# Preparing low-rank tables and output weights in smaller pieces beside attention, with more filling transposes

## The chip, the cores and the metric

One Trainium2 chip, all 8 cores, one launch of one program. The time is that of the slowest core, in device microseconds (us). Each core has five engines that run their own instruction streams and meet at semaphores: TensorE (PE in the rows, its weight loads PEld), VectorE (DVE), ScalarE (ACT), GpSimd (POOL) and SyncE (SP), which issues the transfers. TensorE's clock is granted by the chip at one of two levels, 1.2 or 2.4 GHz; the rows give the mean over a stretch, with 1.00 for the upper level.

## The reference, cut to what matters

```python
x = x + attn_a(layernorm(x))      # q, k clipped and layer-normed, ALiBi, causal, 32 heads of 16
x = x + ffn(layernorm(x))
x = x + attn_b(layernorm(x))      # biases, causal, 32 heads of 16
x = x + ffn(layernorm(x))         # the same weights again

def qlinear(x, q, scale, A, B):   # gate, up, down
    w = (q - 7.5) * (scale * 0.005)[:, None]
    return einsum('bsh,oh->bso', x, w) + 0.02 * (x @ A @ B)

def ffn(x):
    return qlinear(silu(qlinear(x, gate...)) * qlinear(x, up...), down...)
```

x is 4 sequences of 512 rows by 512 columns, float32; the FFN is 1376 wide and the low rank 32.

## The kernel before, in words

**Shares.** Two cores hold one sequence. The even core ("short") computes its first three tiles of 128 rows through all four stages; causal masks let it leave out the fourth. The odd core ("long") computes all four tiles through the first attention and the first FFN, since the second attention needs their keys and values, and from there on only the fourth tile's queries. So the cores have two programs of unlike stage lengths and nearly equal sums.

**Stages.** First attention, FFN, second attention, FFN; a phase switch between them (L171 to L180). Products need more than one pass: every float32 operand is split into a rounded part and a remainder (`high` on ScalarE, `low` on VectorE), and the products of the parts are summed in PSUM.

**An attention's loop.** 16 pairs of heads go through a pipeline of 20 steps (L1007). In step s, TensorE turns the keys and queries of pair s + 1 (L789), makes the scores of pair s (L853), turns the queries with their maxima of pair s - 1, makes the transposed scores of pair s - 2 (masks L821, products L837), and every second step begins or ends the product with the values of four heads (L874): it begins in even steps with the first key tile and ends in odd ones with the rest. VectorE takes the maxima of the scores (L1229), ScalarE the exponentials (L1062) and the copies of turned tiles (L1046, L1051, L1055). Each engine's order is written out by hand; two turning banks and four or five score banks are reused in that order. The first attention of a long core has three parts a step, a short core two; the second attention of a long core has one part (`step_of_one_part`, L928).

**Work placed between the steps of the first attention.** The FFN's low-rank tables are divided by the scales: VectorE makes the scales free of zeros (L1297, L1300, L1354), inverts them in eight pieces (`reciprocal_piece`, L1286), finds the largest low-rank weight (L1322; GpSimd joins the partitions, L1517), makes its scale (L1329), multiplies (`table_products`, L1363) and scales the columns (L1357). ScalarE makes three scaled half-precision copies and the rounded table (`low_tables`, L1117), GpSimd the rounded table's remainder (L1519), VectorE a last remainder (`low_a_rest`, L1339). SyncE stores both parts in DRAM with 16 transfers (L677) and loads them again, laid out for the FFN (`load_ffn_tables`, L389), where ScalarE's first use is L1828. The table's room is that of the normalised rows (`xn`), so ScalarE and VectorE wait for the stores (L1173, L1421) ahead of the norm behind the attention. In both attentions ScalarE copies the output weights in four blocks (`copy_wo`, L1078) from step FIRST_WO on, and VectorE subtracts the rounded block one step later (`wo_rest`, L1244). The first product with them is L904, in step 17 or later.

**Filling transposes.** Where TensorE has to wait, it transposes the identity into a spare bank (`keep_warm`, L243; L246 in the rows), a fixed number of times by place (WARM, L416 and L1541): before the transposes of a norm's tiles (L333), behind them, and in the loop of the second attention of a long core.

**SyncE's order** at the end of the first attention (L713 to L723): wait for the rounded table and store it, wait for its remainder and store it, wait for the last turned key and load the FFN's first three chunks, wait for the stores and the last scores, load the low-rank tables.

Of the kernel before, what the change touches and what calls it, by code (L numbers as in the profile page):

```python
# [86 lines left out]
def program(nc, a, out):  # L87
    ctx = ExitStack()
    with ctx:
# [153 lines left out]
        def keep_warm(pe, dst, n):  # L243

            for _ in range(n):
                pe.transpose(dst[:, 0:P], ident[:], ident[:])  # L246
# [155 lines left out]
        def attention(is_b):  # L402
# [13 lines left out]
            WARM = (2, 20, 10, 8, 9, 3, 5)  # L416
            STEPS = PAIRS + 4
            FIRST_WO = PAIRS - NK - 1
# [123 lines left out]
            def engines(share):  # L542
# [105 lines left out]
                def sync(sp):  # L648
# [60 lines left out]
                    if is_b:  # L709
                        sp.wait_ge(k_turned, PAIRS)  # L710
                        for c in range(FFN_RING):
                            load_chunk(sp, c, is_b)
                    else:  # L713
                        sp.wait_ge(table_rounded, 1)
                        store_table(0, table_hi)
                        sp.wait_ge(table_rest, 1)
                        store_table(1, table_lo)
                        sp.wait_ge(k_turned, PAIRS)
                        for c in range(FFN_RING):
                            load_chunk(sp, c, is_b)  # L720
                        sp.wait_ge(table_stored, 16 * 16)
# [3 lines left out]
                def tensor(pe):  # L725
# [202 lines left out]
                    def step_of_one_part(s):  # L928
# [9 lines left out]
                        if p is not None:  # L938
                            keep_warm(pe, FILLER_BANK, WARM[4] if turned is None else WARM[5])
                        if maxed_pair(s) is not None:  # L940
                            turn_q_with_max(maxed_pair(s))
# [85 lines left out]
                def scalar(act):  # L1027
# [89 lines left out]
                    def low_tables():  # L1117

                        act.wait_ge(a_stat, 5)
                        for copy in range(3):  # L1120
                            act.activation(low_a_flat[:, :, copy * RANK:(copy + 1) * RANK],
                                           a_flat.rearrange("p (c r) -> p c r", r=RANK), ACT.Copy, scale=a_scale)\
                                .then_inc(a_hi, 1)
                        act.wait_ge(table_step, 5)
                        act.copy(table_hi.bitcast(F32R), raw).then_inc(table_rounded, 1)
# [35 lines left out]
                    for s in range(STEPS):  # L1161
                        step(s)
                        if not is_b and s == PAIRS - 4:
                            low_tables()
                        if FIRST_WO <= s < FIRST_WO + NK:
                            copy_wo(s - FIRST_WO)
                        for i in sent_early(s):
                            copy_attn(i)
# [11 lines left out]
                def vector(dve):  # L1180
# [109 lines left out]
                    def prepare_tables(s):  # L1290
# [10 lines left out]
                        if s == 3:  # L1301
                            add_tiny(scales, tiny, table_step)
                        if 4 <= s < 4 + PIECES // 2:
                            reciprocal_piece(2 * (s - 4))
                            reciprocal_piece(2 * (s - 4) + 1)
                        if s == 4 + PIECES // 2:
                            low_a_max()
                        if s == 6 + PIECES // 2:
                            low_a_scales()
                            table_products()  # L1310
                        if s == 7 + PIECES // 2:
                            scale_columns()
                        if s == PAIRS:
                            low_a_rest()
# [90 lines left out]
                    for s in range(STEPS):  # L1405
                        step(s)
                        if FIRST_WO < s <= FIRST_WO + NK:
                            wo_rest(s - FIRST_WO - 1)
# [121 lines left out]
        def ffn(last_layer, gu):  # L1530
# [10 lines left out]
            WARM = (6, 34)  # L1541
# [544 lines left out]
```

## Time and profile before

| | us |
|---|---|
| runs shown | 387.25, 387.36, 397.65 |
| median | 387.36 |
| the profiled execution | 387.22 |
| its span, slowest core (core 3) | 385.4 |
| spans of the eight cores | 378.6 to 385.4 |
| busy on core 3: TensorE, VectorE, ScalarE, GpSimd | 355.3, 230.9, 214.4, 64.3 |

The span is from the first to the last instruction of a core; the profiled time has 1.8 us more around it. Times within rows count from the span's start on their core. In a row of a timeline stand start, length, engine, line, operation, tiles, shapes and count, and in brackets how long the engine sat idle before it and which instruction ended that. On core 3 the first attention lasts to about 169 us, the first FFN to 254, the second attention to 350.

### The profile page before, as it was taken

The numbers are of one execution on the slowest core, as the hardware profiler recorded it, in microseconds if no ns is written. First come the engines' busy times: TensorE is split into PE (matmuls) and PEld (weight loads), VectorE is DVE, ScalarE is ACT, GpSimd is POOL, SyncE is SP. The second block draws the span as 40 slices with busy tenths as digits, with TensorE's granted clock in tenths as the row PEclk, the third lists the DMA queues.
The fourth block names the chain that finished last, engine by engine and source line by source line (L and its number), as shares of the span: only waits on it lengthen the run. The fifth ranks groups of instructions, "written<-read, shape, count | busy, mean of one in ns | idle before, by whom it ended". The sixth has DMA issues, their size and how long they took to land.

```text
span 385.4 us, 7174 instructions; the slowest of 8 cores (378.6 to 385.4 us)
## 1 busy us (share of the span) xinstructions
PE 355.3 (92%) x2662; PEld 248.7 (65%) x2662; DVE 230.9 (60%) x649; ACT 214.4 (56%) x436; POOL 64.3 (17%) x83
## 2 busy tenths in 40 slices
PE   5999978999999899988999999989999999998894
PEld 4788765565555555676556565677887666666682
DVE  3599959988788683155453344475325445624784
ACT  4564546877779987136734344325415767733762
POOL 3573100000000200013334110051960000000000
PEclk9999999999999999998999999998999999969999
DMA  6982001100000289100996500002230000290431
GB/s 188 221 227 15 3 0 58 53 2 0 2 2 3 69 234 214 20 0 3 279 374 192 140 4 0 1 2 35 74 111 0 3 2 2 83 179 18 139 102 37
DMA packets 30425, 29.74 MB, mean 77 GB/s; under 512 B 9840, under 2 KB 20592, under 8 KB 30128
## 3 DMA queue, kind: packets, MB, share of 16 engines
q1 hardware_dynamic: 30384, 29.21, 28.6%
q8 instruction: 24, 0.39, 0.4%
q14 instruction: 17, 0.14, 0.1%
HBM read 28.08 MB, written 1.11 MB: 76 GB/s over the span
## 4 chain that ended last, share of the span: by engine, by line
PE 55%; issue 19%; DVE 10%; ACT 7%; POOL 4%; DMA 3%; SPq 0%; POOLq 0%; DVEq 0%
PE banks L1696 10%; PE banks L782 8%; PE banks L1725 6%; PE banks L874 5%; PE banks L789 5%; DVE banks L1229 4%; PE banks L837 4%; PE banks L853 2%; PE banks L1690 2%; PE banks L821 2%; PE banks L1713 2%; PE banks L1701 2%; DMA xn<-in_bo 2%; POOL wide L646 1%; ACT xn L310 1%
## 5 line engine op out<-in xcount | busy, mean ns | idle before, releaser
L1062 ACT ACTIVATE qkv_or_probs<-banks 128x512 f32<-128x512 f32 x128 | 62.5, 542 | 15.7 <-PE banks L837 14.5
L1229 DVE CUSTOM_DVE_ANT_0 banks<-banks,tri_a 128x512 f32<-128x512 f32 (+3 forms) x128 | 59.4, 520 | 17.2 <-PE banks L853 17.0
L246 PE MATMUL banks<-ident 128*128 128x128 f32 x267 | 38.7, 292 | 5.7 <-POOL ident L1462 4.0
L1696 PE MATMUL banks<-x_parts,gate_up_codes 128*128 128x512 f16 (+1 forms) x176 | 41.8, 380 | 0.0
L782 PE MATMUL banks<-qkv_hi,x_wide_parts 128*128 128x512 f32 x152 | 38.7, 392 | 1.0 <-ACT x_wide_parts L340 0.6
L246 PEld LDWEIGHTS banks<-ident 128*128 128x128 f32 x267 | 32.2, 150 | 8.0 <-POOL ident L1462 4.0
L837 PE MATMUL banks<-qkv_lo 64*128 64x128 f32 (+3 forms) x256 | 33.3, 339 | 0.0
L782 PEld LDWEIGHTS banks<-qkv_hi,x_wide_parts 128*128 128x128 f32 x152 | 28.2, 188 | 7.4 <-issue 0.8
L1046 ACT ACTIVATE qkv_lo<-banks 128x512 fp32r<-128x512 f32 x32 | 19.2, 599 | 23.9 <-PE banks L789 23.8
L1229 DVE CUSTOM_DVE_ANT_0 banks<-banks,tri_b 128x512 f32<-128x512 f32 x32 | 21.6, 716 | 14.5 <-PE banks L853 14.5
L1696 PEld LDWEIGHTS banks<-x_parts,gate_up_codes 128*128 128x128 f16 (+1 forms) x176 | 16.1, 100 | 20.9 <-issue 5.0
L853 PE MATMUL banks<-qkv_lo 64*128 64x512 f32 (+3 forms) x160 | 27.4, 371 | 1.8 <-DVE qp_a L1229 1.7
L298 POOL TENSOR_TENSOR norm_stats<-norm_stats,minus_half 128x1 f32<-128x1 f32 x13 | 7.2, 555 | 117.5 <-DVE norm_stats L293 117.5
L1927 DVE SCALAR_TENSOR_TENSOR hid_first<-banks,scale_gu,hid_first 128x512 f32<-128x512 f32 (+1 forms) x11 | 8.3, 751 | 29.0 <-PE banks L1701 29.0
L837 PEld LDWEIGHTS banks<-qkv_lo 64*128 64x128 f32 x256 | 19.5, 189 | 5.2
L789 PE MATMUL banks<-ident,qp_a 128*128 128x128 f32 x128 | 20.4, 282 | 2.4 <-DVE qkv_lo_or_heads L1240 1.4
L1612 POOL TENSOR_SCALAR dn_first<-wide 128x512 fp32r<-128x512 int32 (+1 forms) x11 | 17.2, 1560 | 30.9 <-DMA wide<-in_down_q_t 26.4
L789 PE MATMUL banks<-ident,wide 128*128 128x128 f32 x128 | 20.8, 285 | 1.6 <-ACT qkv_lo L1055 1.3
L874 PE MATMUL banks<-qkv_or_probs,late_a 128*32 128x512 f32 (+3 forms) x256 | 20.5, 439 | 0.0
L782 PE MATMUL banks<-qkv_lo,x_wide_parts 128*128 128x512 f32 x76 | 20.4, 390 | 0.0
L789 PEld LDWEIGHTS banks<-ident,qp_a 128*128 128x128 f32 x128 | 13.9, 141 | 9.2 <-issue 4.6
L853 PEld LDWEIGHTS banks<-qkv_lo 64*128 64x128 f32 x160 | 14.2, 185 | 7.7 <-issue 4.8
(223 smaller groups left out, 705.1 us busy)
## 6 DMA issues: line engine op xcount, KB each, us to landing
wide<-in_down_q_t SPq DMA_DIRECT2D x20, 256.0 KB, 3.7
qkv_lo_or_heads<-in_Wqkv_t SPq DMA_DIRECT2D x12, 256.0 KB, 5.7
wide<-gate_up_b_parts SPq DMA_DIRECT2D x8, 352.0 KB, 6.3
wide<-in_gate_q_t SPq DMA_DIRECT2D x10, 256.0 KB, 4.8
wide<-in_up_q_t SPq DMA_DIRECT2D x10, 256.0 KB, 5.2
x<-in_x SPq DMA_DIRECT2D x4, 256.0 KB, 4.0
late_a<-in_Wout_t SPq DMA_DIRECT2D x1, 1024.0 KB, 5.0
qkv_lo_or_heads<-in_Wk_t SPq DMA_DIRECT2D x1, 1024.0 KB, 8.6
```

Of the source, the lines that this page charges most:

```text
L246: pe.transpose(dst[:, 0:P], ident[:], ident[:])
L782: t = pe.matmul(dst, wide_parts[:, part, k, i * P:(i + 1) * P], ws[:, o, k, :], start=(part == 0 and ws is qkv_hi and k == 0), stop=(part ...
L789: t = pe.transpose(dst[:, i * P:(i + 1) * P], src[:, i, 2 * p:2 * p + 2, :].rearrange("p h d -> p (h d)"), ident[:])
L837: t = pe.matmul(room(("T", head_unit(turned, part, h)))[:, o:o + w], k_t[hs, turned % K_RING, j * P:(j + 1) * P], q2[hs, turned % 2, QW - ...
L853: t = pe.matmul(room(("S", head_unit(p, part, h)))[:, o:o + w], q1[hs, p % 2, i * P:(i + 1) * P], k_t[hs, p % K_RING, 0:w], start=(at == 0 ...
L874: t = pe.matmul(PV_BANK[h * HW:(h + 1) * HW, QW - w:QW], v_aug[:, j, 4 * n + h, :], probs[:, ring, h % 2, scores.column[j]:scores.column[j ...
L1046: act.activation(k_t[:, p % K_RING, 0:KEYS * P], turn_room("k", p)[:, 0:KEYS * P], ACT.Copy, scale=HD ** -0.5).then_inc(k_ready, 1)
L1062: act.activation(probs[:, p % PROB_RING, h, o:o + w], room(("T", head_unit(p, part, h)))[:, 0:w], ACT.Exp).then_inc(p_ready, 1)
L1229: t = dve.tensor_tensor_reduce(out=src[:, o:o + w], in0=src[:, o:o + w], in1=tri[:, S - w:], scale=-1.0, scalar=BIG, op0=ALU.add, op1=ALU. ...
L1612: engine.tensor_scalar(dn[0:w, c, :], w_ring[0:w, c % RING, 2, :], -Q_ZERO, None, ALU.add)\
L1696: pe.matmul(dst[0:w, 0:W], gu[:, c, g, k, 0:w], xs[:, k, 0:W], start=(k == 0 and xs is x_hi), stop=False)
L1725: t = pe.matmul(bank[i][:], hs[0:w, s, i * P:(i + 1) * P], dn[0:w, c, :], start=(c == 0 and hs is h_hi), stop=False)
```

## The change

The numbers of filling transposes rise: before the first tile of a norm behind an attention 20 to 30, before each further tile 2 to 6, behind the FFN 34 to 42; a new place with 5 stands in those steps of the one-part loop that have transposed scores and no new scores (16 and 17). The output weights are copied two steps earlier, and their remainders are made all four in step 16. ScalarE's four table copies go one each into steps 13 to 16. VectorE inverts one piece a step in steps 5 to 12, and what comes before and after moves by one to three steps. SyncE loads the first chunks before it stores the tables.

```diff
--- before.py
+++ after.py
@@ -413,9 +413,9 @@
             AUX = 3 * HD
             NEG_MAX = AUX + 4
             LAG = 2
-            WARM = (2, 20, 10, 8, 9, 3, 5)
+            WARM = (6, 30, 10, 8, 9, 3, 5, 5)
             STEPS = PAIRS + 4
-            FIRST_WO = PAIRS - NK - 1
+            FIRST_WO = PAIRS - NK - 3
             TMP = 6 if is_b else 9
             K_RING = LAG + 2
             UNSCALE = int(HD ** 0.5)
@@ -711,13 +711,13 @@
                         for c in range(FFN_RING):
                             load_chunk(sp, c, is_b)
                     else:
+                        sp.wait_ge(k_turned, PAIRS)
+                        for c in range(FFN_RING):
+                            load_chunk(sp, c, is_b)
                         sp.wait_ge(table_rounded, 1)
                         store_table(0, table_hi)
                         sp.wait_ge(table_rest, 1)
                         store_table(1, table_lo)
-                        sp.wait_ge(k_turned, PAIRS)
-                        for c in range(FFN_RING):
-                            load_chunk(sp, c, is_b)
                         sp.wait_ge(table_stored, 16 * 16)
                     sp.wait_ge(s_ready, PAIRS * PARTS * 2)
                     load_ffn_tables(sp)
@@ -937,6 +937,8 @@
                         turned_products(0, turned)
                         if p is not None:
                             keep_warm(pe, FILLER_BANK, WARM[4] if turned is None else WARM[5])
+                        elif turned is not None:
+                            keep_warm(pe, FILLER_BANK, WARM[7])
                         if maxed_pair(s) is not None:
                             turn_q_with_max(maxed_pair(s))
                         if starting(s) is not None:
@@ -1114,15 +1116,17 @@
                         act.wait_ge(qkv_in[o][k], 16)
                         act.copy(qkv_hi[:, o, k, :], qkv_raw[:, o, k, :]).then_inc(qkv_h, 1)
 
-                    def low_tables():
-
-                        act.wait_ge(a_stat, 5)
-                        for copy in range(3):
-                            act.activation(low_a_flat[:, :, copy * RANK:(copy + 1) * RANK],
-                                           a_flat.rearrange("p (c r) -> p c r", r=RANK), ACT.Copy, scale=a_scale)\
-                                .then_inc(a_hi, 1)
-                        act.wait_ge(table_step, 5)
-                        act.copy(table_hi.bitcast(F32R), raw).then_inc(table_rounded, 1)
+                    def low_tables(n):
+
+                        if n == 3:
+                            act.wait_ge(table_step, 5)
+                            act.copy(table_hi.bitcast(F32R), raw).then_inc(table_rounded, 1)
+                            return
+                        if n == 0:
+                            act.wait_ge(a_stat, 5)
+                        act.activation(low_a_flat[:, :, n * RANK:(n + 1) * RANK],
+                                       a_flat.rearrange("p (c r) -> p c r", r=RANK), ACT.Copy, scale=a_scale)\
+                            .then_inc(a_hi, 1)
 
                     if is_b:
                         load_table(act, ACT.Exp)
@@ -1160,8 +1164,8 @@
                     copy_q(0)
                     for s in range(STEPS):
                         step(s)
-                        if not is_b and s == PAIRS - 4:
-                            low_tables()
+                        if not is_b and PAIRS - 3 <= s <= PAIRS:
+                            low_tables(s - PAIRS + 3)
                         if FIRST_WO <= s < FIRST_WO + NK:
                             copy_wo(s - FIRST_WO)
                         for i in sent_early(s):
@@ -1298,19 +1302,19 @@
                         if s == 3:
                             dve.wait_ge(table_step, 1)
                             dve.tensor_scalar(tiny, tiny, TINY * TINY, TINY, ALU.is_lt, ALU.mult).then_inc(table_step, 1)
-                        if s == 3:
+                        if s == 4:
                             add_tiny(scales, tiny, table_step)
-                        if 4 <= s < 4 + PIECES // 2:
-                            reciprocal_piece(2 * (s - 4))
-                            reciprocal_piece(2 * (s - 4) + 1)
-                        if s == 4 + PIECES // 2:
+                        if 5 <= s < 5 + PIECES:
+                            reciprocal_piece(s - 5)
+                        if s == 9:
                             low_a_max()
-                        if s == 6 + PIECES // 2:
+                        if s == 11:
                             low_a_scales()
+                        if s == 5 + PIECES:
                             table_products()
-                        if s == 7 + PIECES // 2:
+                        if s == 6 + PIECES:
                             scale_columns()
-                        if s == PAIRS:
+                        if s == PAIRS + 1:
                             low_a_rest()
 
                     def weights_rest(o):
@@ -1404,8 +1408,8 @@
                             low(dve, u)
                     for s in range(STEPS):
                         step(s)
-                        if FIRST_WO < s <= FIRST_WO + NK:
-                            wo_rest(s - FIRST_WO - 1)
+                        for k in range(NK) if s == PAIRS else ():
+                            wo_rest(k)
                         for i in sent_early(s):
                             attn_rest(i)
                     attn_rest(NQ)
@@ -1538,7 +1542,7 @@
 
                 return t[:, n // 2, n % 2 * NK // 2:(n % 2 + 1) * NK // 2, :]
 
-            WARM = (6, 34)
+            WARM = (6, 42)
             local, (dn, low_b, low_ad, low_bd, hid, h_hi, h_lo, sd, sd_tiny) = arena(
                 "last" if last_layer else "first",
                 ("dn", [P, NC, D], F32R), ("low_b", [P, 2, IP], F32R),
```

## Rows read from the trace of the kernel before

**Rows 1.** Cores view: span and mean granted clock of TensorE, four of eight cores.

```profile
core 3: 385.4 us, clock 0.980
...
core 4: 383.8 us, clock 0.974
...
core 5: 381.6 us, clock 0.994
...
core 7: 380.0 us, clock 0.997
```

**Rows 2.** Busy time by stretch, core 3: length, busy us, granted clock (PEclk), DMA.

```profile
173.37:180.39 7.02, 5.42 (x33) 4.61 (x34) 5.21 (x15) 4.30 (x9) 1.21 (x3) 0.76 0.00 0
...
339.07:349.37 10.30, 10.30 (x100) 7.40 (x101) 1.97 (x7) 3.36 (x10) 0.00 (x0) 0.67 0.88 170
```

**Rows 3.** The same view, core 7, the same two stretches of work.

```profile
173.45:179.38 5.93, 4.07 (x33) 3.42 (x34) 5.17 (x15) 4.30 (x9) 1.20 (x3) 1.00 0.00 0
...
336.56:344.02 7.46, 7.36 (x100) 5.37 (x101) 1.96 (x7) 3.36 (x10) 0.00 (x0) 1.00 1.05 204
```

**Rows 4.** Timeline of TensorE, core 3, loop of the first attention.

```profile
75.37 0.50 PE L853 MATMUL banks<-qkv_lo 64*128 64x384 f32 x4 [0.29 <-DVE qp_a L1229]
...
75.80 1.07 PE L874 MATMUL banks<-qkv_or_probs,late_a 128*32 128x512 f32 x8
...
87.96 1.06 PE L874 MATMUL banks<-qkv_or_probs,late_a 128*32 128x512 f32 x8
...
112.08 1.07 PE L874 MATMUL banks<-qkv_or_probs,late_a 128*32 128x512 f32 x8
...
124.03 1.07 PE L874 MATMUL banks<-qkv_or_probs,late_a 128*32 128x512 f32 x8
...
129.81 0.66 PE L789 MATMUL banks<-ident,qp_a 128*128 128x128 f32 x4 [0.80 <-ACT qkv_lo L1046]
...
137.26 1.06 PE L874 MATMUL banks<-qkv_or_probs,late_a 128*32 128x512 f32 x8
```

**Rows 5.** Groups by line and form, core 3: busy us, mean ns, idle before.

```profile
L1288 DVE RECIPROCAL xn<-xn 128x104 f32<-128x104 f32 x8 | 5.8, 772 | 0.0
```

**Rows 6.** Timeline of VectorE, core 3, the scan that begins step 10.

```profile
110.56 0.70 DVE L1229 CUSTOM_DVE_ANT_0 banks<-banks,tri_a 128x512 f32<-128x512 f32 x1 [0.81 <-PE banks L853]
```

**Rows 7.** Timeline of ScalarE, core 3, steps 12 and 17 of the first attention.

```profile
126.17 1.30 ACT L1121 ACTIVATE low_a<-xn,small 128x256 f16<-128x256 f32 x3
...
127.37 0.88 ACT L1125 CAST tiny_a<-xn 128x832 fp32r<-128x832 f32 x1
...
150.23 0.59 ACT L1067 COPY o_s_a<-banks 128x512 f32<-128x512 f32 x1 [0.81 <-PE banks L874]
```

**Rows 8.** Timeline of TensorE, core 3, waits of the first two norms.

```profile
169.46 2.35 PE L246 MATMUL banks<-ident 128*128 128x128 f32 x20
...
173.37 0.63 PE L333 MATMUL banks<-ident,xn 128*128 128x128 f32 x4 [1.57 <-ACT xn L310]
...
253.46 3.87 PE L246 MATMUL banks<-ident 128*128 128x128 f32 x34
...
258.72 0.63 PE L333 MATMUL banks<-ident,xn 128*128 128x128 f32 x4 [1.38 <-ACT xn L310]
```

**Rows 9.** Timeline of TensorE, core 7, first norm and second attention's tail.

```profile
177.08 0.60 PE L333 MATMUL banks<-ident,xn 128*128 128x128 f32 x4
...
336.56 0.30 PE L789 MATMUL banks<-ident,qp_b 128*128 128x128 f32 x1 [0.55 <-DVE qp_b L1229]
...
339.87 0.43 PE L874 MATMUL banks<-qkv_or_probs,late_b 128*32 128x128 f32 x8
...
348.16 0.63 PE L333 MATMUL banks<-ident,xn 128*128 128x128 f32 x4 [1.09 <-DVE xn L317]
```

**Rows 10.** Instructions of one tile (the ring named wide), core 3, 140 to 185 us.

```profile
L1828 ACT CAST low_b_first<-wide x1: 388/388/388, 180.9 to 180.9; 128x256 fp32r<-128x256 f32 x1
```

**Rows 11.** Instructions of one tile (the rounded table), core 3: ns min/median/max.

```profile
L680 SPq DMA_DIRECT2D gate_up_b_parts<-tiny_a x4: 313/419/630, 128.3 to 131.2; - x4
```

## The prediction

> **What bounds the kernel now.** I read the cores first, because the time is that of the slowest one. The odd ("long") cores 3, 5 and 7 run the same instructions on equal shapes, and yet core 3 needs 385.4 us at a mean granted clock of 0.980 and core 7 only 380.0 at 0.997 [rows 1]. The even ("short") core 4 stands at 383.8 and 0.974. So part of the time is a clock that falls on some cores.
>
> Second, busy time by stretch shows where. From the first transpose of the norm behind the first attention to the first matmul of the FFN core 3 takes 7.02 us at a granted clock of 0.76 and core 7 5.93 us at 1.00; from the last wait of the second attention's loop to its last output block core 3 takes 10.30 us at 0.67 and core 7 7.46 at 1.00 [rows 2, 3]. A mean of 0.76 is a stretch spent partly at the lower of two levels, 1.2 instead of 2.4 GHz. These dips cost 7.02 - 5.93 = 1.09 us and 10.30 - 7.46 = 2.84 us. The rest of 385.4 - 380.0, 5.4 - 1.09 - 2.84 = 1.5 us, goes by subtraction to the third place where core 3's clock is down, the norm behind the first FFN.
>
> Third, the order of time on TensorE in the first attention's loop. The products with the values begin once in two steps: at 75.80, 87.96, 112.08, 124.03 and 137.26 us [rows 4]. Two steps take 12.16 us while VectorE inverts two pieces a step (75.80 to 87.96), 11.95 without a burst (112.08 to 124.03), and 13.23 where ScalarE does its four table copies (124.03 to 137.26). With TensorE otherwise nearly without gaps there, I take 11.95 as its own pace.
>
> **The change part by part** (against the profiled 387.22 us: span 385.4 plus 1.8 around it; the median shown, 387.36, is 0.1 more).
>
> *Table copies on ScalarE.* Before, three scalings (1.30 us) and one rounding (0.88) stand in a row in step 12 [rows 7], and TensorE waits 0.80 us for the key copy queued behind them [rows 4]. Spread over steps 13 to 16, a step gets one scaling of some 0.4. Output weights are copied in steps 9 to 12 instead of 11 to 14, so no step but the ones before gets a second extra copy. Gain: 13.23 - 11.95 = 1.28 us; what bounds next is TensorE itself. The rounding lands in step 16, where ScalarE waits 0.81 us for TensorE before the next copy [rows 7]: 0.88 into 0.81 costs 0 to 0.1, and if that cover went, 0.9. I take 0.
>
> *Reciprocals on VectorE.* Eight of 0.772 us [rows 5], two a step in steps 4 to 7, become one a step in steps 5 to 12. Step 9, which has no such work before, ends with VectorE waiting 0.81 us for TensorE [rows 6]: one piece fits, two don't. That gives back 12.16 - 11.95 = 0.21 us for each of the two old pairs: 0.42. But steps 9, 11 and 13 now hold a second duty (the maximum of the low-rank weights, their scale, the table products); two pieces cost 0.21 a pair, so I charge 0.1 for each of two pairs and 0.05 for the third: 0.25 lost, bounds 0 and 0.63. Adding the tiny value moves from step 3 to step 4; TensorE waits 0.29 us for VectorE after step 3 [rows 4], and I take that as the gain, bounds 0 and 0.8.
>
> *Output-weight remainders.* Four subtractions leave steps 12 to 15 for step 16, in which VectorE has no maxima. By the nearest row, a scan of the same 512 columns (0.70 us [rows 6]), they need 2.8 us; they lie beside TensorE's steps 16 and 17, and the first output product comes after those. I take 0; without that cover up to 2.8.
>
> *SyncE's queue.* The loads of the FFN's first chunks go ahead of the 16 table stores, and the stores wait for step 16, some 20 us later than before. 16 issues at 0.42 us [rows 11] are 6.7 us; behind them are the low-rank tables, which ScalarE reads at 180.9 [rows 10]. Stores issued from about 149 end at about 158; doubling that time for the loads still leaves over 10 us. ScalarE and VectorE wait for the same stores ahead of the norm's scaling, whose first tile is done at 173.37 [rows 8]: 15 us of room, in which GpSimd's subtraction of the rounding remainder fits too, and its next work is that norm's. Cost 0; if the room were gone, every us of lateness would be one of the time.
>
> *Fillers in the norms.* 20 fillers take 2.35 us and 34 take 3.87 [rows 8]: (3.87 - 2.35) / 14 = 0.109 each at full clock. Ten more before the first tile are 1.09 us into a wait of 1.57; eight more behind the FFN 0.87 into 1.38 [rows 8]; ten more behind the second attention 1.09 into 1.09 [rows 9]: 0 to 0.1, I take 0.05. Four more between tiles are 0.44: before the fourth tile there is no wait at all (the row at 177.08 has none [rows 9]), so that tile is 0.44 later, and with it the FFN. Cost 0.44, bounds 0 and 0.5.
>
> *Fillers in the tail.* Five (0.55 us) in step 16 fall into a wait of 0.55 [rows 9]: 0. Five in step 17 stand ahead of a chain that TensorE sets; of their 0.55 about 0.15 is given back before the values' products at 339.87 [rows 9]. Cost 0.4, bounds 0 and 0.6.
>
> Work alone: -1.28 - 0.42 + 0.25 - 0.29 + 0.05 + 0.44 + 0.4 = -0.85 us on a long core, bounds -2.5 and +0.2 while the covers hold.
>
> *What the fillers buy.* Where idle time falls from 1.57 to 0.5, I expect no dip. Then the slowest core is a long one without dips. Core 7 is one, at 380.0; core 5 lost (1 - 0.994) x 381.6 = 2.3 us of clock against core 7's 1.1 [rows 1], at most 1.2 us in a stage, so without dips it ends at about 380.4 to 381.6; I take 380.8. Forecast: 380.8 - 0.85 + 1.8 = 381.75, rounded 381.8; from core 7's start with 1.4 gained to core 5's latest with 0.5 gained, 380.4 to 382.9.
>
> In the tail I am less sure. Cores 3 and 7 have the same wait of 0.55 us there, and one falls [rows 2, 3, 9]. The Trainium skill (TensorE: Matmul & The Clock Gate, HAM oscillation) lays a falling clock to idle gaps between groups of matmuls; by that rule the five in step 17, where there is no gap, are cost alone, and a fall whose cause is the rest of the tail stays. The trace shows a fall where the gaps are short, so it doesn't settle this; it is in rival B.
>
> **Rivals.**
>
> *B, one dip stays on the slowest core*, at the norm (1.09 to 1.5 us) or the tail (2.84): 381.8 + 1.1 to 2.8 = 382.9 to 384.6. For it: equal cores differ today, and the short cores have falls in stages that the change doesn't touch (core 4 loses 2.6% of 383.8, some 10 us, of clock [rows 1]; with only the burst's 1.3 us gone it ends at 382.5 + 1.8 = 384.3). Against it: most dips follow the waits that are filled.
>
> *C, the fillers hold nothing* and some core takes core 3's three dips: 387.22 - 0.85 = 386.4. Against it: core 3's three waits get shorter by more than half.
>
> *D, slower: the fillers are issued at the lower clock.* They then take twice as long, and in the norm behind the first attention 30 x 0.218 = 6.5 us stand in a wait of 3.91 (169.46 to 173.37 [rows 8]): +2.6 us on top of C, 389.0. It decides as soon as more than about six of the thirty run at the lower level, since 30 x 0.109 = 3.27 leaves 0.64. For it: core 3 has a dip ending shortly ahead of the second attention's norm [rows 2]. Against: in the rows the fall comes after the fillers, not before.
>
> *E, more comes free:* no overrun in steps 9 to 13, the full 0.8 at step 3, no late fourth tile, with core 7's start: 380.0 - 2.5 + 1.8 = 379.3.
>
> **How the numbers follow.** The forecast (A, 380.4 to 382.9) 0.50, B 0.28, C 0.12, D 0.05, E 0.05. The range from 380.2 to 386.4 takes in A and B and half of C, and leaves out some 0.16. A difference of 2%, 7.75 us, is about what a measurement of this kernel can tell from no change: faster means under 379.6, which only E reaches (0.04); slower means over 395.1 (0.01); the rest, 0.95, is within 2%.
>
> **What would show it.** Two steps across step 12 take about 12.0 instead of 13.2 us; TensorE waits for no key copy there. The granted clock of the three stretches is 1.00 on the slowest core, and they last about 5.9 + 0.4, 6.9 and 7.5 + 0.4 us. The low-rank tables have landed before ScalarE asks. I am wrong if a long core still shows 0.7 or 0.8 in one of them (B, C), if the transposes of a norm start later than their tiles are ready (D), or if ScalarE or VectorE waits for a table store.

## The result and the profile after

The changed kernel takes 381.7 us in the median of four runs (381.49 to 383.0) against 387.31 of the kernel before (three of its four between 386.88 and 387.36; the fourth, 397.65, is a slow run). The two medians are in a ratio of 0.986; the estimate on record from the runs of both is 0.989 with a 95% interval of 0.985 to 0.994. That is faster by 1.1 to 1.4% and inside 2%. Forecast were 381.8 and "within 2%". The time came out, though not all of the terms behind it did, and the core that ends last is another one than forecast.

The profiled execution took 381.79 us. The cores view of it:

```profile
core 1: 379.7 us, clock 0.997
...
core 3: 378.8 us, clock 0.997
core 4: 379.9 us, clock 0.987
...
core 7: 379.1 us, clock 0.995
```

Against [rows 1] core 3 lost 6.6 us, core 7 only 0.9: the long cores now lie within 0.9 us of one another (core 1 at 379.7 is the longest). The one that ends last is core 4, a short one, and it has the lowest clock. Busy time by stretch, core 3, the first norm and the second attention's tail (length, busy us by engine, granted clock):

```profile
171.45:177.81 6.36, 5.37 (x45) 4.72 (x45) 5.21 (x15) 4.29 (x9) 1.21 (x3) 1.00 0.01 3
334.98:342.84 7.86, 7.86 (x107) 5.94 (x106) 3.78 (x10) 3.36 (x10) 0.00 (x0) 1.00 1.07 199
```

The clock stays at its upper level (1.00, which is 2.4 GHz) where [rows 2] had 0.76 and 0.67. Against core 7's 5.93 and 7.46 us of [rows 3] the stretches are 0.43 and 0.40 longer: that is what the new fillers cost where nothing covers them. Timeline of TensorE, core 3, the loop of the first attention:

```profile
74.78 0.50 PE L837 MATMUL banks<-qkv_lo 64*128 64x384 f32 x4
75.12 0.45 PE L853 MATMUL banks<-qkv_lo 64*128 64x384 f32 x4
...
75.50 1.06 PE L874 MATMUL banks<-qkv_or_probs,late_a 128*32 128x512 f32 x8
...
87.44 1.07 PE L874 MATMUL banks<-qkv_or_probs,late_a 128*32 128x512 f32 x8
...
99.40 1.07 PE L874 MATMUL banks<-qkv_or_probs,late_a 128*32 128x512 f32 x8
...
111.39 1.06 PE L874 MATMUL banks<-qkv_or_probs,late_a 128*32 128x512 f32 x8
...
123.38 1.06 PE L874 MATMUL banks<-qkv_or_probs,late_a 128*32 128x512 f32 x8
...
132.28 0.66 PE L789 MATMUL banks<-ident,qp_a 128*128 128x128 f32 x4 [0.27 <-DVE qkv_lo_or_heads L1244]
...
135.33 1.06 PE L874 MATMUL banks<-qkv_or_probs,late_a 128*32 128x512 f32 x8
```

Two steps now take 11.94, 11.96, 11.99, 11.99 and 11.95 us, one after the other; the 13.23 of [rows 4] and its wait of 0.80 for the key copy are gone. The 0.29 us wait for VectorE ahead of the first of them is gone as well. What it was worth is read with one more row of before, of the same timeline:

```profile
74.57 0.51 PE L837 MATMUL banks<-qkv_lo 64*128 64x384 f32 x4
```

From there to the products with the values were 75.80 - 74.57 = 1.23 us; now they are 75.50 - 74.78 = 0.72, so 0.51 less and not 0.29. The idle time in the row counts from the end of the matmuls ahead (74.57 + 0.51 = 75.08), but where nothing holds them the next ones start 0.16 us before that end (75.12 against 74.78 + 0.50). That makes 0.45 of the 0.51; the rest lies between the scores and the products (75.80 - 75.37 before, 75.50 - 75.12 now). VectorE on core 3, where the second duty of step 9 stands behind an inversion:

```profile
108.88 0.80 DVE L1292 RECIPROCAL xn<-xn 128x104 f32<-128x104 f32 x1
109.59 0.36 DVE L1328 TENSOR_REDUCE small<-xn 128x1 f32<-128x256 f32 x1
109.99 0.15 DVE L1331 TENSOR_REDUCE small<-small 128x1 f32<-128x1 f32 x1
110.06 0.69 DVE L1233 CUSTOM_DVE_ANT_0 banks<-banks,tri_a 128x512 f32<-128x512 f32 x1
```

The scan at 110.06 has no idle time before it, where [rows 6] had 0.81: the second duty uses up the cover, and TensorE hardly sees it (11.99 for 11.95). TensorE in the norms of core 3:

```profile
167.53 3.44 PE L246 MATMUL banks<-ident 128*128 128x128 f32 x30
...
171.45 0.63 PE L333 MATMUL banks<-ident,xn 128*128 128x128 f32 x4 [0.47 <-ACT xn L310]
...
175.51 0.60 PE L333 MATMUL banks<-ident,xn 128*128 128x128 f32 x4
...
250.85 4.75 PE L246 MATMUL banks<-ident 128*128 128x128 f32 x42
...
256.11 0.63 PE L333 MATMUL banks<-ident,xn 128*128 128x128 f32 x4 [0.52 <-ACT xn L310]
```

The waits of 1.57 and 1.38 us of [rows 8] are 0.47 and 0.52, and the transposes are not late for their tiles, which rival D would have shown. The rounded table and its stores, core 3 (two rows of ScalarE's timeline):

```profile
147.37 0.89 ACT L1123 CAST tiny_a<-xn 128x832 fp32r<-128x832 f32 x1
148.29 0.59 ACT L1069 COPY o_s_a<-banks 128x512 f32<-128x512 f32 x1
```

and two rows of the views of one tile, the rounded table and the ring:

```profile
L680 SPq DMA_DIRECT2D gate_up_b_parts<-tiny_a x4: 334/418/418, 148.3 to 151.0; - x4
...
L1832 ACT CAST low_b_first<-wide x2: 388/498/609, 178.3 to 182.5; 128x256 fp32r<-128x256 f32 x1, 128x512 fp32r<-128x512 f32 x1
```

The stores are issued from 148.3 on; the low-rank tables are read at 178.3, 0.5 us behind the FFN's first product, as before, and neither ScalarE nor VectorE waits for a store ahead of the norm. Now the short core that ends last: TensorE of core 4,

```profile
114.44 0.52 PE L884 MATMUL banks<-ident,o_s_a 128*128 128x128 f32 x3 [0.54 <-ACT o_s_a L1069]
...
116.66 0.47 PE L904 MATMUL banks<-x_wide_parts,qkv_hi 128*128 128x512 f32 x1 [0.73 <-ACT qkv_hi L1078]
...
117.69 0.63 PE L904 MATMUL banks<-x_wide_parts,qkv_hi 128*128 128x512 f32 x1
```

its ScalarE,

```profile
113.03 0.89 ACT L1123 CAST tiny_a<-xn 128x832 fp32r<-128x832 f32 x1
113.80 0.49 ACT L1069 COPY o_s_a<-banks 128x384 f32<-128x384 f32 x1
```

and two stretches of it:

```profile
117.00:121.00 4.00, 4.00 (x17) 2.30 (x15) 0.11 (x1) 0.00 (x0) 0.00 (x0) 0.57 0.34 76
202.00:206.00 4.00, 3.29 (x10) 2.84 (x11) 1.84 (x3) 1.63 (x3) 0.46 (x1) 0.57 0.00 0
```

The copy of an attention block is queued on ScalarE behind the rounding, TensorE waits 0.54 us for it and 0.73 more two products later, and shortly behind that a product of 512 columns takes 0.63 instead of 0.40 us: the lower level (1.2 GHz). Cores 0 and 2 show the same, core 6 the waits alone. The fall at 202 is in the norm behind the FFN. Each costs core 4 some 1.5 us: its output products take 17.4 us up to the next norm against core 6's 15.85, the norm and the products behind it up to the second attention's first turned query 30.5 against 29.0.

Of before, one row belongs here, TensorE of core 4 in step 12:

```profile
103.07 0.55 PE L789 MATMUL banks<-ident,qp_a 128*128 128x128 f32 x3 [1.33 <-ACT qkv_lo L1046]
```

On a short core the burst was a wait of 1.33 us, and on cores 0, 2 and 4 the clock fell behind it. That wait and that fall are gone: from the first product with the values to the first output product core 4 now takes 53.1 us instead of 56.8.

### The profile page after: what moved, and what is told of

The parts are those of the page before. It is cut to its first block, busy times and chain, and to the rows that moved or that the text cites. A ratio compares the mean times of both kernels' runs of the same rounds, so it can differ in the third digit from the quotient of the medians.

```text
span 379.9 us, 7026 instructions; the slowest of 8 cores (378.8 to 379.9 us)
## 1 busy us (share of the span) xinstructions
PE 350.0 (92%) x2582; PEld 250.9 (66%) x2582; DVE 219.1 (58%) x686; ACT 203.6 (54%) x419; POOL 68.6 (18%) x85
## 4 chain that ended last, share of the span: by engine, by line
PE 74%; DVE 13%; ACT 5%; issue 4%; POOL 1%; PEldq 1%; PEld 1%; POOLq 1%; SPq 0%; DVEq 0%; ACTq 0%
PE banks L1700 15%; PE banks L782 10%; PE banks L789 8%; PE banks L1729 8%; PE banks L874 6%; PE banks L837 5%; DVE banks L1233 4%; PE banks L853 3%; PE banks L821 3%; PE banks L246 3%; PE banks L1717 2%; PE banks L1705 2%; PE banks L904 1%; PE banks L908 1%; PE banks L905 1%
## 5 line engine op out<-in xcount | busy, mean ns | idle before, releaser
L1700 PE MATMUL banks<-x_parts,gate_up_codes 128*128 128x384 f16 (+1 forms) x352 | 64.8, 327 | 0.0
L1064 ACT ACTIVATE qkv_or_probs<-banks 128x256 f32<-128x256 f32 (+1 forms) x128 | 55.8, 489 | 15.5 <-PE banks L837 13.4
L1233 DVE CUSTOM_DVE_ANT_0 banks<-banks,tri_b 128x384 f32<-128x384 f32 (+1 forms) x96 | 38.0, 456 | 17.9 <-PE banks L853 17.9
L1700 PEld LDWEIGHTS banks<-x_parts,gate_up_codes 128*128 128x128 f16 (+1 forms) x352 | 32.1, 100 | 22.7 <-issue 2.6
L1233 DVE CUSTOM_DVE_ANT_0 banks<-banks,tri_a 128x384 f32<-128x384 f32 (+1 forms) x96 | 38.0, 455 | 9.9 <-PE banks L853 9.6
L837 PE MATMUL banks<-qkv_lo 64*128 64x384 f32 (+2 forms) x192 | 28.5, 347 | 0.0
L853 PE MATMUL banks<-qkv_lo 64*128 64x384 f32 (+2 forms) x192 | 24.3, 305 | 0.5 <-DVE qp_a L1233 0.3
L1931 DVE SCALAR_TENSOR_TENSOR hid_last<-banks,scale_gu,hid_last 128x384 f32<-128x384 f32 (+1 forms) x11 | 6.8, 617 | 25.7 <-PE banks L1705 25.7
L1048 ACT ACTIVATE qkv_lo<-banks 128x384 fp32r<-128x384 f32 x32 | 15.9, 496 | 9.0 <-PE banks L789 8.9
L789 PE MATMUL banks<-ident,qp_b 128*128 128x128 f32 x96 | 16.9, 285 | 1.9 <-DVE qkv_lo_or_heads L1244 1.4
L1053 ACT CAST qkv_lo<-banks 128x384 fp32r<-128x384 f32 x32 | 15.4, 480 | 4.6 <-PE banks L789 4.6
```

The costliest lines, as they stand in the source:

```text
L789: t = pe.transpose(dst[:, i * P:(i + 1) * P], src[:, i, 2 * p:2 * p + 2, :].rearrange("p h d -> p (h d)"), ident[:])
L837: t = pe.matmul(room(("T", head_unit(turned, part, h)))[:, o:o + w], k_t[hs, turned % K_RING, j * P:(j + 1) * P], q2[hs, turned % 2, QW - ...
L853: t = pe.matmul(room(("S", head_unit(p, part, h)))[:, o:o + w], q1[hs, p % 2, i * P:(i + 1) * P], k_t[hs, p % K_RING, 0:w], start=(at == 0 ...
L1048: act.activation(k_t[:, p % K_RING, 0:KEYS * P], turn_room("k", p)[:, 0:KEYS * P], ACT.Copy, scale=HD ** -0.5).then_inc(k_ready, 1)
L1064: act.activation(probs[:, p % PROB_RING, h, o:o + w], room(("T", head_unit(p, part, h)))[:, 0:w], ACT.Exp).then_inc(p_ready, 1)
L1233: t = dve.tensor_tensor_reduce(out=src[:, o:o + w], in0=src[:, o:o + w], in1=tri[:, S - w:], scale=-1.0, scalar=BIG, op0=ALU.add, op1=ALU. ...
```

## The experiments

Three things were open: whether the fillers hold the clock or the new timing does, what each part of the table work is worth, and what the short cores' new wait costs. Absolute times differ between the chips (the kernel before takes 387.0 to 388.1 us on the others used here), so times are given as ratios to the kernel before on the same chip, and stages are compared in the profiles. For the same reason long cores stand 1 to 3 us above the spans that the expectations give, and the times above the times (old_fillers 385.2 for 382 to 385, spread_only 386.1 for 383 to 386, late_round 384.3 for 381.0 to 381.6): an early slowing of the clock on those chips (last section), which no edit touches.

**Fillers as before (old_fillers).**

```diff
-WARM = (6, 30, 10, 8, 9, 3, 5, 5)
+WARM = (2, 20, 10, 8, 9, 3, 5, 0)
-WARM = (6, 42)
+WARM = (6, 34)
```

> The changed kernel with the filler counts of before (20 and 2 in the attention norms, 34 behind the FFN, none in step 17 of the tail). If the fillers hold the clock: a long core without falls ends at 379.1 - 0.43 - 0.37 = 378.3 us, but in each run some long cores show a granted clock near 0.7 to 0.8 in the first norm, the FFN's norm or the tail (+1.1 to +2.8 us each), slowest span 380 to 383, time 382 to 385. If instead the falls went because the new order of the work moved the stages in time: all long cores at 378.3, clocks as in the changed kernel, time 381.5 or less, set by the short cores.

Ratio 0.993 (0.989 to 0.998), 385.2 us. Busy time by stretch, core 1's first norm,

```profile
173.31:180.13 6.82, 5.62 (x32) 4.81 (x33) 5.20 (x15) 4.29 (x9) 1.21 (x3) 0.75 0.01 2
```

and core 3's norm behind the FFN with what follows, and its tail:

```profile
258.00:268.87 10.87, 9.90 (x46) 7.94 (x47) 6.21 (x15) 5.82 (x10) 1.81 (x4) 0.84 0.18 51
338.33:347.30 8.97, 8.87 (x100) 6.40 (x101) 3.77 (x10) 3.36 (x10) 0.00 (x0) 0.81 0.99 190
```

The falls are back on cores 1, 3 and 5, with the work of the changed kernel. So it was the fillers, not the new timing.

**The new fillers alone (fillers_only).** The edit is the reverse, with step 16's and 17's `keep_warm(pe, FILLER_BANK, WARM[7])`, in the kernel before.

> The kernel before with the new filler counts and nothing else. If the fillers hold the clock: no fall on any long core, long cores at 380.0 + 0.44 + 0.4 = 380.8 us; the short cores keep the 1.34 us wait for the key copy and the fall behind it (102 to 110 us), but lose the fall in the first norm, so 381 to 383; time 382.8 to 385. If the fillers hold nothing: long cores up to 386, as in the kernel before plus 0.8.

Ratio 0.996 (0.993 to 0.999). No long core falls in any of the three places; core 3, first norm, and the norm behind the FFN with what follows:

```profile
175.75:182.11 6.36, 5.37 (x45) 4.72 (x46) 5.20 (x15) 4.30 (x9) 1.20 (x3) 1.00 0.01 3
260.44:269.80 9.36, 8.38 (x47) 6.70 (x47) 6.19 (x15) 5.83 (x10) 1.82 (x4) 1.00 0.19 58
```

Its long cores end at 380.7 to 383.1, where 380.8 was expected: cores 1 and 3 carry that early slowing. The time was 385.9, above the 382.8 to 385.

Over all profiles: three kernels with the old counts (before, old_fillers, spread_only) have 12 long cores and 36 such stretches, and a fall in 11 of them, 3 in the first norm, 5 behind the FFN, 3 in the tail. Five with all the new counts (after, again, fillers_only, late_round, pairs_back) have 20 long cores and 60 stretches, and no fall. The short cores agree in the two norms behind their attentions: 8 falls in 24 such norms with the old counts, none in 40 with the new.

**The ScalarE copies alone (spread_only).** The kernel before with `low_tables(n)` in steps 13 to 16 and SyncE's loads ahead of the stores.

> The kernel before with only ScalarE's four table copies spread over steps 13 to 16 and SyncE's loads ahead of the table stores. If the burst was worth 1.28 us: the two steps across step 12 take about 12.0 us instead of 13.2 on a long core, long cores without falls end at 378.7 us, and the short cores lose the 1.34 us wait and the fall behind it; falls in the norms and the tail stay, so slowest span 381 to 384, time 383 to 386. If the cost comes back where the rounding stands now (step 16): long cores gain under 0.5 us.

Ratio 0.994 (0.991 to 0.998). The two steps across step 12, TensorE of core 3:

```profile
125.59 1.06 PE L874 MATMUL banks<-qkv_or_probs,late_a 128*32 128x512 f32 x8
...
137.55 1.06 PE L874 MATMUL banks<-qkv_or_probs,late_a 128*32 128x512 f32 x8
```

11.96 us instead of 13.23: 1.27, and nothing comes back on a long core. On the short cores the loop lost its wait in step 12 and the fall behind it; two of them have the fall at the output products instead.

**VectorE's table work as before (pairs_back).**

```diff
-if s == 4:
+if s == 3:
     add_tiny(scales, tiny, table_step)
-if 5 <= s < 5 + PIECES:
-    reciprocal_piece(s - 5)
+if 4 <= s < 4 + PIECES // 2:
+    reciprocal_piece(2 * (s - 4))
+    reciprocal_piece(2 * (s - 4) + 1)
...
```

> The changed kernel with VectorE's table work as before: tiny value added in step 3, two reciprocals a step in steps 4 to 7, low-rank maximum and scale in steps 8 and 10. By the forecast's terms: 0.29 + 0.42 - 0.25 = 0.46 us more on a long core. By the profile of the changed kernel against that of spread_only: 0.49 up to the first product with the values and 0.38 behind it, 0.87 in all, so that the second duties in steps 9, 11 and 13 cost nothing. Time of the kernel up by as much where a long core ends last.

Ratio 0.992 (0.989 to 0.995). TensorE of core 3:

```profile
77.57 0.50 PE L853 MATMUL banks<-qkv_lo 64*128 64x384 f32 x4 [0.30 <-DVE qp_a L1233]
78.00 1.06 PE L874 MATMUL banks<-qkv_or_probs,late_a 128*32 128x512 f32 x8
...
90.19 1.06 PE L874 MATMUL banks<-qkv_or_probs,late_a 128*32 128x512 f32 x8
```

The wait of 0.3 us is back, and two steps take 12.19 again. Over the long cores it is 0.50 up to the first product with the values and 0.37 from there to the first output product (medians 22.88 and 76.95 us, in the changed kernel 22.38 and 76.58), so 0.87 and not 0.46.

**The rounding one step later (late_round).**

```diff
-if not is_b and PAIRS - 3 <= s <= PAIRS:
+if not is_b and PAIRS - 3 <= s < PAIRS:
     low_tables(s - PAIRS + 3)
...
     copy_attn(i)
+if not is_b and s == PAIRS + 1:
+    low_tables(3)
```

> The changed kernel with the rounding of the table issued by ScalarE behind step 17 instead of step 16. In the profile of the changed kernel three short cores wait 0.54 us for the copy of an attention block queued behind that rounding, and the clock falls from the first output product on (13.35 us for the output products against 11.86 on core 6). If the 0.54 us wait is what makes it fall: wait gone, fall gone on every short core, short cores at 379.5 - 0.5 - 1.5 = 377.5 us; long cores stay at 378.8 to 379.7, time 381.0 to 381.6. If the 0.73 us wait behind it is enough: only 0.5 us gone, falls stay, short cores at 379.0. Long cores pay nothing in either case, as ScalarE has 5.7 us without work behind step 17.

Ratio 0.990 (0.987 to 0.993). TensorE of core 0, and its stretch 117 to 121 by busy time:

```profile
113.56 0.52 PE L884 MATMUL banks<-ident,o_s_a 128*128 128x128 f32 x3
...
115.78 0.47 PE L904 MATMUL banks<-x_wide_parts,qkv_hi 128*128 128x512 f32 x1 [0.73 <-ACT qkv_hi L1078]
```

```profile
117.00:121.00 4.00, 4.00 (x38) 2.30 (x37) 1.02 (x2) 1.24 (x3) 1.49 (x1) 1.00 0.38 84
```

The 0.54 us wait is gone and the 0.73 behind it stays, and the clock stays up on all four short cores; they end at 375.4 to 376.1 us. That is 3 to 4 below the changed kernel's, but not all of it comes from this edit. By stage it takes 0.5 us from each short core between the first product with the values and the first output product (52.6 against 53.1), and 1.5 from the output products of those that had the fall (15.85 against 17.35), just as expected. The rest lies in other stages, for the most part before that loop: core 6 had no fall at the output products, and 3.0 of its 4.0 us are in the first projections. In the eight profiles with the rounding in step 16 on the new ScalarE order (after, again, old_fillers, spread_only, no_tail, few_between, few_ahead, pairs_back) 13 of 32 short cores fall there; in the four with it behind step 17, none of 16. The time doesn't show it: a long core ends last in every run.

**Fewer fillers in the first norm (few_between, few_ahead).** `WARM[0]` 6 to 2; `WARM[1]` 30 to 20.

> The changed kernel with two fillers instead of six between the tiles of the attention norms. If the thirty ahead of the first tile hold the clock alone: the first norm takes 5.93 us instead of 6.36 on all long cores, with no fall, 0.43 us less. If the six are needed: a fall in the first norm on one or two long cores, 6.7 to 7.0 us there.

> The changed kernel with 20 instead of 30 fillers ahead of the first tile of the attention norms, six between the tiles as now. If the ten are needed: a fall in the first norm on some long cores (6.36 plus 0.8 to 1.1 us) or on some short ones (6.7 instead of 5.48), also in the norm behind the second attention of the short cores (6.1 to 6.8 instead of 5.51). If the wait between tiles is what matters: 6.36 and 5.48 on all cores. In both cases no time is won where the clock holds, as the fillers lie in the wait for the first tile.

Ratios 0.992 (0.990 to 0.995) and 0.989 (0.984 to 0.995). Core 1 of few_between:

```profile
175.59:181.52 5.93, 4.07 (x32) 3.41 (x33) 5.17 (x15) 4.30 (x9) 1.20 (x3) 1.00 0.01 3
```

5.93 us on all four long cores and no fall; few_ahead gives 6.36 or 6.37 and no fall in that norm on any core. So in these profiles either half is enough, and the four between the tiles are pure cost. With 3 falls in 12 before, four cores without one are a small sample. The three trim kernels below also have two between the tiles, and with them it is 16 long cores without a fall for the thirty alone; for the twenty with six between it stays at four.

**The tail (no_tail, trim_no_tail, trim_16).** no_tail is the changed kernel with `WARM[7]` = 0. Its expectation says that five fillers in step 16 were there before; they weren't, and no_tail leaves out those of both steps.

> The changed kernel without the five fillers in step 17 of the second attention's tail (the five in step 16 were there before and stay). If they are cost alone: the second attention's loop on the long cores takes 42.9 us instead of 43.3, on all four, with no fall. If they hold the clock: 42.9 on most, but a fall in the tail on one or two long cores of the profile or in some executions, where the stretch takes 44.4 to 45.7 us, as on one long core of four with the filler counts of before.

Ratio 0.994 (0.990 to 0.998). From the first product with the values to the first output product 42.9 us on all four long cores, no fall, though the wait of 0.55 us in step 16 is back. The next runs take the two gains found so far, and the last of them tells step 16 from step 17: trim is late_round with `WARM[0]` = 2, trim_no_tail is trim with `WARM[7]` = 0, trim_16 is trim with

```diff
-elif turned is not None:
+elif s == PAIRS:
     keep_warm(pe, FILLER_BANK, WARM[7])
```

and again is the changed kernel itself.

> The changed kernel once more, unchanged, beside the two below on one chip. Long cores as in its first profile, with no fall in the norms or the tail; one to three short cores with the 0.54 us wait and a fall behind it at the output products. Ratio to the kernel before about 0.989 to 0.992.

> The changed kernel with the rounding behind step 17, as in late_round, and two fillers instead of six between the tiles, as in few_between. If the two add up: first norm 5.93 us on long cores with no fall, short cores 3 to 3.5 us shorter than the changed kernel's, so that a long core always ends last; time 0.4 us under the changed kernel's on the same chip. If six between the tiles are needed in some executions: a long core over its usual span by 0.6 to 1.1 us now and then, and a median not lower.

> As trim, and without the five fillers in step 17 of the tail. If those are cost alone: 0.37 us under trim, 42.9 us on every long core in the second attention's loop. If they hold the clock: a fall in the tail on some long core (44.4 to 45.7 us), or in the times long cores 1.5 to 2.8 us over their usual span in more executions than in trim, and a median no lower.

> As trim, with the tail's five new fillers in step 16 alone, where TensorE waits 0.55 us, and none in step 17. (The runs no_tail and trim_no_tail left out the five of both steps; what is said of step 16 in the expectation of no_tail is wrong: its five are new as well.) If step 17's five are cost alone: the second attention's loop takes 42.9 us on all four long cores with no fall, 0.4 us under trim, and the wait of 0.55 us is filled; spans of long cores as in trim_no_tail, median ratio to the kernel before about 0.988. If step 17's hold the clock: a fall in the tail on some long core, 44 us or more.

Ratios: again 0.992 (0.989 to 0.994; its core 1 falls at 69 to 76 us, inside the first attention's loop, where it hadn't been seen), trim 0.990 (0.986 to 0.993), trim_no_tail 0.988 (0.984 to 0.992), trim_16, on another chip, 0.989 (0.985 to 0.992). TensorE of core 3, steps 16 and 17, in trim,

```profile
336.57 0.77 PE L246 MATMUL banks<-ident 128*128 128x128 f32 x5
...
339.20 0.77 PE L246 MATMUL banks<-ident 128*128 128x128 f32 x5
339.92 1.04 PE L246 MATMUL banks<-ident 128*128 128x128 f32 x8
...
340.88 0.43 PE L874 MATMUL banks<-qkv_or_probs,late_b 128*32 128x128 f32 x8
```

and in trim_16:

```profile
336.59 0.77 PE L246 MATMUL banks<-ident 128*128 128x128 f32 x5
...
339.38 1.04 PE L246 MATMUL banks<-ident 128*128 128x128 f32 x8
...
340.52 0.43 PE L874 MATMUL banks<-qkv_or_probs,late_b 128*32 128x128 f32 x8
```

Both have step 16's five; from them to the values' products at the end are 4.31 and 3.93 us. Step 17's five cost 0.38, and without them no long core falls. Step 16's are free, as they lie in the wait; whether they hold the clock stays open: of the long cores with that wait 3 of 20 fall in the tail (3 of the 12 of before, old_fillers and spread_only, none of the 8 of no_tail and trim_no_tail), of those without it none. trim and trim_16 add up by stage, 0.43 and 0.38 us on the long cores; on the short ones the gain by stage is 0.5 us and 1.5 more where the fall at the output products goes, not the 3 to 3.5 that were expected from spans of different chips. By time none of the four is told from another, as their intervals overlap.

## Why the prediction was right, and where it wasn't

| term, long core | forecast us | measured us | from |
|---|---|---|---|
| ScalarE's burst | -1.28 | -1.28 (13.23 to 11.95), alone -1.27 | loop; spread_only |
| two old pairs of inversions | -0.42 | -0.42 (24.32 to 23.90) | loop |
| second duties in steps 9, 11, 13 | +0.25 | +0.07 (11.96 + 11.95 to 2 x 11.99) | loop |
| adding the tiny value | -0.29 | -0.51 (1.23 to 0.72) | loop |
| output-weight remainders, SyncE's order | 0 | 0 | loop, stores |
| first norm's fourth tile | +0.44 | +0.43 | stretches |
| other norms | +0.05 | about 0 | fillers_only: 9.36 to 9.41 behind the FFN, core 7 before 9.38 |
| tail | +0.4 | +0.40; step 17 alone 0.38 | stretches; trim_16 |
| sum | -0.85 | -1.31 | |

Core 7, which had none of the three falls, gives the same from its own stages: 0.49 us less up to the first product with the values, 1.61 less from there to the first output product, 0.44 more in the first norm and 0.37 more in the second attention, together -1.29. Its span is only 0.9 shorter, as its other stages, which the change leaves alone, took some 0.4 longer.

*Right.* The burst and the inversions, read from two-step periods, came out to the hundredth. The price of a filler outside a wait came out too, and so did the cover of SyncE's queue. The main step, that the falls on the long cores follow the filled waits and go with them, is shown from both sides by old_fillers and fillers_only.

*Mis-sized.* "I charge 0.1 for each of two pairs and 0.05 for the third": the step has 0.81 us of cover [rows 6], and a piece of 0.80 with 0.5 of a second duty costs TensorE 0.03 or 0.04 in two steps; step 13, the third, holds no inversion at all, as the eighth piece is in step 12. "I take that as the gain" of 0.29 was 0.22 short: I read the idle time in TensorE's row as the whole price of the wait, but it counts from the modelled end of matmuls that the next ones would have overlapped. The burst I had priced by periods, not by its 0.80 of idle time, and there the price held. Together the work gained 0.46 more than forecast.

*Wrong: "The rounding lands in step 16 ... 0.88 into 0.81 costs 0 to 0.1".* That is so on a long core, whose copy follows at once and keeps nobody waiting. I had read the room on a long core only. On the short ones the same order makes a wait of 0.54 us, and with it the clock falls on three of four; late_round shows the wait as its cause. It cost a short core 0.5 us of waiting, and 1.5 more of clock where it fell, against my 0 to 0.1.

*Wrong: "Then the slowest core is a long one".* In the profiled execution it is core 4, by 0.2 us. So a fall did stay on the slowest core, as rival B has it, yet in the output products and behind the FFN and on a short core; my sign of a clock of 1.00 on the slowest core failed there, with 0.57 at 202 to 206 us. The two falls cost core 4 some 3 us and the time only 0.2, because that core had room: its loop without the old burst's wait and the fall behind it gained 3.7 us, where rival B gave it 1.3. Part of the room is chance: before, core 4 had a fall at 36 to 40 us too, in projections that the change doesn't touch, and this time it had none. In the other three runs a long core ends last. The long core's end was forecast at 380.8 - 0.85 = 379.95; the longest is 379.7, and with core 4 at 379.9 and 1.9 around it the time is 381.8. That the number is this close is luck in part: on the long cores the larger gain of the work, 0.46, is partly met by a longest core that without falls was about 379.7 + 1.31 = 381.0 instead of 380.8.

*What the fillers are and where they count.* The Trainium skill (TensorE: Matmul & The Clock Gate, HAM oscillation) says that idle gaps between groups of matmuls bring the clock down; by that rule step 17's fillers, where there is no gap, would be cost alone. trim_16 agrees: 0.38 us, and no fall without them. The same page of the Trainium skill (TensorE: Matmul & The Clock Gate, Part 4: PE-mode transpose) says that a transpose doesn't count as a busy TensorE for the clock in the way a matmul does. By that rule the fillers, which are transposes of the identity, would hold nothing, which is rival C. The runs say otherwise: with them 0 falls in 60 stretches, without the added ones 11 in 36.

## What to carry to other kernels

When cores run programs of unlike shape, read the cover of a moved piece on each kind of core: the same order that is free on one can be a wait on the other. A filling transpose is free inside a wait and costs up to its full 0.11 us outside one (0.43 us for four ahead of the fourth tile, 0.38 for five in step 17), so count the waits place by place (the fourth tile, step 17) before raising one number for all of them. Work that comes in bursts beside a steady loop is priced well by the loop's period with and without the burst.

## What was not expected of the hardware

A clock between the two levels. On the other chips most cores show a stretch early in the first projections, about 23 to 40 us, that neither kernel's change touches. Two windows of core 3 of trim_16, 1 us of it and the whole stretch:

```profile
29.00:30.00 1.00, 1.00 (x6) 0.82 (x5) 1.00 (x3) 1.00 (x2) 1.00 (x3) 0.81 0.32 50
...
23.00:36.00 13.00, 13.00 (x52) 10.82 (x51) 12.93 (x28) 6.91 (x12) 7.13 (x13) 0.83 0.48 86
```

TensorE is busy for all of the 13 us, so no wait lies in them, and the clock stands at 0.81 for microseconds, which is neither the 0.5 nor the 1.00 of the other rows. The same stretch has 1.00 and 59 matmuls instead of 52 on the first chip, before and after the change alike. It costs a long core 1.5 to 2.2 us (42.3 to 43.0 us from the first projection to the first turned key, instead of 40.8; 43.9 on two cores), and is why times of different chips are not compared here. The Trainium skill (TensorE: Matmul & The Clock Gate, Seeing it yourself) describes a limiter that takes a die to 13/16, 0.8125, of the full clock once three of its cores run dense matmuls, and holds it there while the load lasts. The 0.81 agrees. The extent and the length do not: in late_round cores 6 and 7 show it and cores 4 and 5 of the same die don't, in spread_only it is the other way round, and core 3 of trim_16 is back at 1.00 from 36 us on, in the same products.

Falls on the short cores behind the FFN are not cured by 42 fillers: the changed kernel's core 4 shows one at 202 to 206 us, and the second profile of the same kernel one on core 0. They are rarer: 8 of 12 short cores with 34 fillers, 10 of 44 with 42. What sets off those that remain was not tried.
